# Decoder layer on one core: the expert layers computed for two sequences at a time, and the softmax division moved from VectorE to GpSimd

## What was changed

The expert layers are computed for a pair of sequences, half of the experts at a time: U = n-2 is a half (four experts, both sequences of a pair, 224 columns) in its first three up-projections, and V = n-3 the half in its last up-projection, its gates and its down-projections. Each expert's up-projection now fills parts of two banks, g2 and z. The down-projection has the weights as the stationary side and leaves features by tokens; VectorE adds each half to accT, TensorE turns it back once in a pair, and the last statistics and norm follow for two sequences. The pipeline has one iteration more. In both attentions the un-normalised heads with their softmax sums are copied out of PSUM by ScalarE into the memory of oT, and GpSimd takes the reciprocals (a power of -1) and multiplies; VectorE did both before, from PSUM.

```diff
+FILLS = {
+    "g0": [("A", u) for u in ("qk", "sc0", "sc2", "pt0", "pt2", "pv", "aoT", "k0", "v01")],
+    "g1": [("A", u) for u in ("v", "sc1", "sc3", "pt1", "pt3", "ao", "proj", "k1", "x1T", "q", "v2")],
+    "g2": [("V", "up3"), ("C", "coT"), ("C", "x2T"), ("U", "up0"), ("U", "up1"), ("U", "up2")],
+    "z": [("V", "up3"), ("C", "pv"), ("C", "co"), ("C", "wo"), ("C", "r1"), ("U", "up0"), ("U", "up1"), ("U", "up2")],
+    "y": [("U", "wT"), ("V", "wbcA"), ("V", "wbcB"), ("V", "y"), ("V", "yt"), ("C", "logits")],
+}
...
+class Half(Seq):
+
+
+    def __init__(self, n):
+        super().__init__(n)
+        self.pair, self.first = n // 2, SHARE * (n % 2)
+        self.ends_pair = n % 2 == 1
+        self.slots = slice(2 * (self.pair % 2), 2 * (self.pair % 2) + 2)
...
+def roles(n):
+
+    seq = lambda kind, k: kind(k) if 0 <= k < NB else None
+    return {"A": seq(Seq, n + 1), "B": seq(Seq, n), "C": seq(Seq, n - 1), "D_": seq(Seq, n - 2),
+            "U": seq(Half, n - 2), "V": seq(Half, n - 3)}
...

-
-    fixed = lambda n: Seq(0, n, n % 2) if 0 <= n < NB else None
-    for n in range(-1, NB + 2):
-        iteration(fixed(n + 1), fixed(n), fixed(n - 1), fixed(n - 2))
+    for n in range(-1, NB + 3):
+        iteration(**roles(n))
...
-        x2 = [sb(f"x2_{p}", [T, D]) for p in range(2)]
-        x2T = sb("x2T", [P, DC, T])
+        x2 = sb("x2", [T, D])
+        x2T = sb("x2T", [P, DC, 4, T])
+        accT = sb("accT", [P, DC, PAIR])
...
+            norms = [0]
+
+            def normalize(which, seq, use, ready):
+
+                norms[0] += 1
+                is_drained(pool, which, seq, use)
+                heads = heads_tok.rearrange("p (h v) -> p h v", h=NH)
+                nc.gpsimd.tensor_tensor(rden[:, :], heads[:, :, HD], minus_one[0:T, 0:1].to_broadcast([T, NH]), ALU.pow)\
+                    .then_inc(rden_ready, 1)
+                pool.wait_ge(rden_ready, norms[0])
+                nc.gpsimd.tensor_tensor(att[:, :].rearrange("p (h d) -> p h d", h=NH), heads[:, :, 0:HD],
+                                        rden[:, :].unsqueeze(2).to_broadcast([T, NH, HD]), ALU.mult).then_inc(ready, 1)
+
+            def gate_hidden(V, e):
+
+                if e in (0, SHARE // 2):
+                    pool.wait_ge(silu_h, V.at(2, 1 if e == 0 else 2))
+                is_drained(pool, "y", V, "wbcA" if e < SHARE // 2 else "wbcB")
                 nc.gpsimd.tensor_tensor(hid[:, e, :, :], hid[:, e, :, :],
-                                        gate_bc[:, e, :].unsqueeze(1).to_broadcast([P, HC, T]), ALU.mult)\
+                                        gate_bc[:, e, :].unsqueeze(1).to_broadcast([P, HC, PAIR]), ALU.mult)\
                     .then_inc(gated, 1)
...
                         negate_max(B, s)
+                    if s == 2 and C:
+                        normalize("z", C, "co", att_cross_ready)
+                    if s == 4 and A:
+                        normalize("g1", A, "ao", att_self_ready)
...
-                    if s == 1 and D_:
-                        for e in range(SILU_FIRST):
-                            gate_hidden(D_, e)
-                    if s == 2 and D_:
-                        for e in range(SILU_FIRST, NE):
-                            gate_hidden(D_, e)
+                    if s == 1 and V:
+                        gate_hidden(V, 0)
+                        gate_hidden(V, 1)
+                    if s == 2 and V:
+                        gate_hidden(V, 2)
+                        gate_hidden(V, 3)
...
+            def heads_out(which, seq, use):
+
+                src = banks[which][0]
+                evacuate(which, seq, use, [(heads_tok.rearrange("p (h v) -> p h v", h=NH),
+                                            src[0:T, 0:NH * QUAD].rearrange("p (h v) -> p h v", h=NH)[:, :, 0:HV])])
+
+            def up_out(U, e):
+
                 for c in range(HC):
-                    last = nc.scalar.activation(hid[:, e, c, :], banks[which][0][:, T * c:T * c + T], ACT.Identity, bias=eb1_s[:, e, c:c + 1])
-                last.then_inc(banks[which][3], 1)
-
-            def silu(C, part):
-
-                experts = range(SILU_FIRST) if part == 0 else range(SILU_FIRST, NE)
-                for e in experts[-2:]:
-                    is_drained(act, up_bank(e), C, f"up{e}")
-                cols = hid[:, experts[0]:NE if part else SILU_FIRST, :, :].rearrange("p e c t -> p (e c t)")
+                    which, col = ("g2", "z")[c // 2], PAIR * (c % 2)
+                    if c % 2 == 0:
+                        is_filled(act, which, U, f"up{e}")
+                    last = nc.scalar.activation(hid[:, e, c, :], banks[which][0][:, col:col + PAIR], ACT.Identity,
+                                                bias=eb1_s[:, U.first + e, c:c + 1])
+                    if c % 2:
+                        last.then_inc(banks[which][2], 1)
+
+            def silu(U, part):
+
+                first = SHARE // 2 * part
+                for which in ("g2", "z"):
+                    is_drained(act, which, U, f"up{first + 1}")
+                cols = hid[:, first:first + SHARE // 2, :, :].rearrange("p e c t -> p (e c t)")
                 nc.scalar.activation(cols, cols, ACT.Silu).then_inc(silu_h, 1)
...
                     if s == 1:
-                        if D_:
-                            gates_out(D_, "wbcA")
+                        if V:
+                            gates_out(V, "wbcA")
                         if C:
                             evacuate("z", C, "pv", [(oT[:, :], z_ps[:, 0:HG * T])])
-                        if D_:
-                            gates_out(D_, "wbcB")
+                        if V:
+                            gates_out(V, "wbcB")
                         if B:
                             probs_out(B, 0, 0)
-                        if D_:
-                            silu(D_, 1)
+                        if V:
+                            silu(V, 1)
+                        if C:
+                            heads_out("z", C, "co")
...
                                 last = nc.scalar.activation(r1z[:, c, :], z_ps[:, T * c:T * c + T], ACT.Identity, bias=rb1_s[:, c:c + 1])
                             last.then_inc(z_drained, 1)
-                            act.wait_ge(w_ffn_in, W_FFN_IN)
-                            up_out(C, 0)
                         if A:
                             evacuate("g0", A, "aoT", [(attT[:, :, :], two(g0))])
-                        if C:
-                            up_out(C, 1)
                     if s == 5:
                         if is_first(A):
                             act.wait_ge(w_in, W_IN)
                         if A:
                             keys_out(A, 0)
                             keys_out(A, 1)
-                        if C:
-                            up_out(C, 2)
+                        if U:
+                            act.wait_ge(w_ffn_in, W_FFN_IN)
+                            up_out(U, 0)
...
+                        if U:
+                            silu(U, 0)
+                        if C or U:
...
+                    else:
+                        if B:
+                            probs_out(B, s - 1, 0)
+                        if s == 3 and A:
+                            heads_out("g1", A, "ao")
+                        if B:
+                            probs_out(B, s - 1, 1)
...
-            def normalize(which, seq, use):
-
-                src, _, _, drained = banks[which]
...
-                heads = src[0:T, 0:NH * QUAD].rearrange("p (h v) -> p h v", h=NH)
-                link(nc.vector.reciprocal(rden[:, :], heads[:, :, HD]))
-                nc.vector.tensor_tensor(att[:, :].rearrange("p (h d) -> p h d", h=NH), heads[:, :, 0:HD],
-                                        rden[:, :].unsqueeze(2).to_broadcast([T, NH, HD]), ALU.mult).then_inc(drained, 1)
-
...
+            def combine(V):
+
+                is_filled(dve, "y", V, "y")
+                y = y_ps[:, 0:DC * PAIR].rearrange("p (c t) -> p c t", c=DC)
+                if V.ends_pair:
+                    nc.vector.tensor_tensor(accT[:, :, :], accT[:, :, :], y, ALU.add).then_inc(y_drained, 1)
+                else:
+                    nc.vector.scalar_tensor_tensor(accT[:, :, :], x2T[:, :, V.slots, :].rearrange("p c n t -> p c (n t)"), 2.0, y,
+                                                   ALU.mult, ALU.add).then_inc(y_drained, 1)
+
+            def out_stats(V):
+
+                is_filled(dve, "y", V, "yt")
+                for i in range(2):
+                    link(nc.vector.bn_stats(out_st[:, i, :], y_ps[0:T, D * i:D * i + D]))
+                    last = nc.vector.bn_aggr(out_mv[:, i, :], out_st[:, i, :])
+                last.then_inc(out_stats_ready, 1)
+
+            def out_norm(V):
+
+                dve.wait_ge(out_rstd_ready, V.pair + 1)
+                wait(dve, out_done, 32 * V.pair)
+                for i in range(2):
```

(177 more changed lines are left out.)

160 lines of the change are left out of this document (72 added, 88 removed).

## The computation

```python
x = layernorm(x + attn(x, W_qkv, W_proj, b_proj))            # 16 heads of 16, over 112 tokens

def xattn(x, ctx):                                           # 16 heads of 16, 375 keys
    Q, K, V = heads(x @ Wq.T + bq), heads(ctx @ Wk.T + bk), heads(ctx @ Wv.T + bv)
    topk_scores, topk_indices = jax.lax.top_k(Q @ K.T / 4, 32)
    context = softmax(topk_scores) @ V[topk_indices]
    return context @ Wo.T + bo
x = layernorm(x + xattn(x, ctx))

def ffn(t):                                                  # D = 256, H = 512, 8 experts, top 2
    logits = silu(t @ rw1 + rb1) @ rw2 + rb2
    w = softmax(logits where among its row's top 2, else -inf)
    eh = silu(einsum('td,edh->teh', t, ew1) + eb1)
    eo = einsum('teh,ehd->ted', eh, ew2) + eb2
    return t + einsum('te,ted->td', w, eo)
x = layernorm(x + ffn(x))
```

## Baseline

| | before |
|---|---|
| time, median of 3 runs | 1161.02 us (1154.77 to 1162.39) |
| profiled execution, its own time | 1158.68 us |
| its span in the trace | 1156.6 us |
| TensorE busy (PE) | 1064.4 us, 92% |
| weight loads (PEld, beside PE) | 851.0 us, 74% |
| VectorE busy (DVE) | 1025.6 us, 89% |
| ScalarE busy (ACT) | 798.6 us, 69% |
| GpSimd busy (POOL) | 514.6 us, 44% |
| chain that ended last | DVE 45%, PE 39%, issue 11%, ACT 4% |

### Profiler output for the unedited kernel

The page is one execution under the profiler, slowest core; times in us unless marked ns, Lnnn a source line. Parts: engine busy times, 40 slices in busy tenths (PEclk is TensorE's granted clock), DMA queues, the critical chain, the costliest instruction groups (busy, mean ns, idle before and its releaser), DMA issues.

```text
span 1156.6 us, 25043 instructions
## 1 busy us (share of the span) xinstructions
PE 1064.4 (92%) x8580; PEld 851.0 (74%) x8580; DVE 1025.6 (89%) x3156; ACT 798.6 (69%) x1983; POOL 514.6 (44%) x774
## 2 busy tenths in 40 slices
PE   5677699999999999999999999999999999989797
PEld 4445487877878787877778787877777787777685
DVE  1699999999999999999999999999999999999310
ACT  3344587786968777686968778686868778685632
POOL 2224236363544536353544537354544536344323
PEclk8869699999999999999999999999999999999799
DMA  3070000000000000000000000000000000000000
GB/s 111 22 297 17 1 23 2 26 2 13 16 5 23 1 27 1 27 1 14 15 5 23 2 26 1 17 12 13 16 1 27 1 27 2 6 1 5 1 5 4
DMA packets 11789, 24.26 MB, mean 21 GB/s; under 512 B 2216, under 2 KB 8336, under 8 KB 11408
## 3 DMA queue, kind: packets, MB, share of 16 engines
q1 hardware_dynamic: 11216, 14.26, 4.4%
q10 hardware_dynamic: 448, 8.41, 1.7%
HBM read 20.83 MB, written 1.84 MB: 20 GB/s over the span
## 4 chain that ended last, share of the span: by engine, by line
DVE 45%; PE 39%; issue 11%; ACT 4%; DMA 0%; DVEq 0%; POOL 0%; POOLq 0%; SPq 0%; ACTq 0%
DVE topn L669 17%; DVE left L677 17%; PE y_ps L861 12%; PE z_ps L782 6%; PE g L782 6%; PE s_ps L782 4%; PE t_ps L847 4%; DVE top L663 3%; DVE left L673 2%; PE g L833 2%; DVE nmax_self L687 2%; PE g L875 1%; PE g L798 1%; ACT e_left L441 1%; DVE gate L730 1%
## 5 line engine op out<-in xcount | busy, mean ns | idle before, releaser
L677 DVE MATCH_REPLACE8 left<-topn,left 128x375 f32<-128x375 f32 x672 | 353.3, 533 | 0.0
L669 DVE MAX8 topn<-left 128x8 f32<-128x375 f32 x672 | 344.4, 540 | 3.8
L345 POOL TENSOR_TENSOR e_all<-e_all,e_left 128x375 f32<-128x375 f32 x224 | 216.4, 988 | 96.0 <-ACT e_left L441 95.9
L861 PE MATMUL y_ps<-ew_s,hid 128*112 128x256 f32 x1024 | 238.6, 382 | 0.0
L861 PEld LDWEIGHTS y_ps<-ew_s,hid 128*112 128x112 f32 x1024 | 175.7, 178 | 39.2 <-issue 5.2
L424 ACT ACTIVATE pT<-t_ps 125x384 f32<-125x384 f32 x224 | 113.1, 505 | 104.5 <-PE t_ps L847 102.7
L847 PEld LDWEIGHTS t_ps<-ident,e_all 128*125 128x125 f32 x672 | 98.1, 194 | 83.9 <-issue 70.3
L847 PE MATMUL t_ps<-ident,e_all 128*125 128x128 f32 x672 | 127.5, 300 | 25.8 <-ACT pT L424 17.7
L364 POOL TENSOR_TENSOR hid<-hid,gate_bc 128x448 f32<-128x448 f32 x128 | 141.3, 1137 | 13.1 <-ACT gate_bc L424 13.1
L338 POOL TENSOR_TENSOR nmax<-top,minus_one 128x2 f32<-128x2 f32 x112 | 21.4, 191 | 269.0 <-DVE top L663 267.4
L782 PE MATMUL z_ps<-x2T,ew_s 128*128 128x112 f32 x1024 | 132.2, 285 | 4.7 <-ACT hid L476 4.7
(11 more groups left out here) (131 smaller groups left out, 1479.5 us busy)
## 6 DMA issues: line engine op xcount, KB each, us to landing
ew_s<-in_ew ACTq DMA_DIRECT2D x2, 4096.0 KB
ctxT_s<-in_ctxT SPq DMA_DIRECT2D x16, 375.0 KB, 3.1
x0T<-in_xT SPq DMA_DIRECT2D x16, 112.0 KB, 2.2
x<-in_x SPq DMA_DIRECT2D x16, 112.0 KB, 2.0
out_x<-xo SPq DMA_DIRECT2D x16, 112.0 KB, 1.9
wqkv_s<-in_wqkv SPq DMA_DIRECT2D x1, 512.0 KB, 4.2
wqkv_s<-in_wqkv SPq DMA_DIRECT2D x1, 256.0 KB, 4.4
wproj_s<-in_wproj SPq DMA_DIRECT2D x1, 256.0 KB, 3.0
```

The costliest lines, as they stand in the source:

```text
L345: nc.gpsimd.tensor_tensor(e_all[p][:, j, :], e_all[p][:, j, :], e_left[:, j, :], ALU.subtract)\
L669: found[j] = step(nc.vector.max(topn[:, j, :], left[p][:, j, :]))
L677: ins = nc.vector.match_replace(left[p][:, j, :], topn[:, j, :], left[p][:, j, :], LOWEST)
L861: last = nc.tensor.matmul(y_ps[0:T, 0:D], hid[:, e, c, :], ew2_s[:, e, c, :], start=False, stop=(e == NE - 1 and c == HC - 1))
```

## Timing with the edit

The edit cost 9.2% of the run time.

The changed kernel takes 1278.36 us (median of 4 runs, 1260.67 to 1283.87) against 1160.49 us: 1.092 times the time of before, with a 95% interval of 1.087 to 1.098.

A forecast was written before the change was run, and what follows sets the result against it. The prediction took VectorE to pace the steady part, with TensorE right beside it, and then priced the drain: 1161 - 21 (VectorE) - 7 (idle time) + 20 (drain), about 1153 us, range 1134 to 1174.

The forecast's parts named there:

- VectorE paces the kernel, and a shorter VectorE gives its time back in each iteration: Steady part: VectorE, busy 195.15 of 200 us, sets the pace; about 1.3 us shorter in each of some 16 iterations.
- the forecast's gain of 28 us in the steady part: Steady part: 21 us from a shorter VectorE plus 7 us from its idle time shrinking.
- VectorE loses about 21 us: VectorE, some 16 iterations: division's reciprocal and product go, a costlier 448-column sum comes; about 1.3 us less each, 21 in all.
- TensorE, relieved, only lets VectorE's idle time shrink: Steady part: TensorE saves 3 to 5 us an iteration, so VectorE's idle time shrinks, another 5 to 8 us gained.
- the 3 to 5 us that were forecast: TensorE, each iteration: time saved because up-projections handle twice the columns per weight load.
- The drain pays 20 us: After the last search: a third, mostly serial iteration of some 25 us, less a few from shorter ones before; 20 us more.
- put at about 12 us each: Drain: four down-projections with two sequences take about 12 us, where the last eight took 15.70 us.
- The strongest way to the other side: TensorE clocked lower in stretches or waiting for GpSimd's division: steady gain lost, longer drain stays, 1178 us; slower by over 1%: 0.18.

## Review

### Why the prediction was wrong

The main cause of the measured loss (1.092 times, 107 us): with experts for two sequences, TensorE's expert work comes in half as many pieces, each some 1.7 times as long (3.2 us against 1.9), and three dependent steps of each iteration that had such a piece beside them have none. TensorE, which issues in one fixed order, stands idle there, in one iteration for 1.62, 1.15 and 0.45 us, its granted clock falls to 0.61 over the next 8.2 us, and VectorE waits for scores that come late. Cutting the same work into halves and putting them where the single experts had been brought the whole change from 1268 to 1183 us. What is left is the longer drain, 107 against 77 us, and 6 us ahead of the search, less the 12 us by which the search is then shorter than before.

- **VectorE paces the kernel, and a shorter VectorE gives its time back in each iteration.** This step failed. It was read from a trace in which VectorE was busy for 195 of 200 us, but so was TensorE, and TensorE's work was priced by its length and not by its place. After the change VectorE was busy for only 176 to 180 of 200 us; its waits for scores between 400 and 800 us rose from 3.4 to 39.0 us, and the time from the first to the last search round rose from 1037.9 to 1120.7 us. Once the pieces stood in the old places, that time was 1026 us, 12 us under the one of before: the forecast's gain of 28 us in the steady part was real in kind, of less than half the size, and not there in the change as it was made.
- **VectorE loses about 21 us.** The division's two instructions were 21.6 us of its time (6.8 + 6.8 us of products and 4.0 + 4.0 us of reciprocals), and the new sum over 448 columns took 0.61 us as estimated; the two sums of a pair take 9.8 us against 6.7 for the old residual, so that 18.5 us of the 21 are there. (The term's own rows give 1.2 us an iteration and 19 us, where it says 1.3 and 21.) VectorE's busy time still fell by only 10.2 us, from 1025.6 to 1015.4. The norms of x1 and x2 went from 13.2 to 22.3 us, as told at the end, and the gates' operations gave 7.5 us back; these items do not add up to the 10.2 us, and the rest was not traced.
- **TensorE, relieved, only lets VectorE's idle time shrink.** This is the step that turned the sign. The relief was real: with the pieces cut, half of an expert's projection for two sequences takes 1.69 us, where a whole one for one sequence took 1.95 (up) or 1.89 (down), which over sixteen such pieces is 3.7 us an iteration, within the 3 to 5 us that were forecast. But the time became idle time ahead of dependent steps instead of slack: TensorE's idle share between 400 and 800 us rose from 2.5% to 8.1%, and to 9.2% with the pairs alone (division on VectorE).
- **The drain pays 20 us.** This term was too small. The drain grew by 35 us in the full change, and by 29 us with the division left on VectorE: two halves' down-projections of 14.4 and 14.1 us, put at about 12 us each, stand behind one another where one of 15.7 us stood.
- **The strongest way to the other side: gaps lower TensorE's clock, or it waits for GpSimd's division, 1178 us.** The mechanism was named rightly, as a rival to the forecast. Its price was not: it was counted as a gain that is lost, and no time was worked out for the power. The trace of before had rows for it: a power of one element in each partition took GpSimd 548 ns, where an addition of the same shape took 189 ns. Sixteen elements took 2.90 us. Both parts of the rival came true at once and made each other worse. The division moved alone cost 8 us, with single experts beside it; the pairs alone cost 73 us; both cost 107 us. With the pieces back in the old places GpSimd's division cost 3 us over VectorE's (1183 against 1180 us).

The row of that power between 400 and 800 us, from the trace of the kernel before (in front of the last stroke the busy us and the mean ns of one):

```profile
L332 POOL TENSOR_TENSOR ln_rs<-ln_ve,minus_half 112x1 f32<-112x1 f32 x19 | 10.4, 548 | 1.5
```

How much is the clock and how much the waits: in the stretch after the three waits the granted clock averaged 0.61, that is mostly 1.2 GHz, and the keys' product took 3.47 us instead of 2.69. Matmuls whose results nobody reads, put into these waits (3.65 us of work in the iteration read), made the full change 34 us faster (1234 us), with a mean granted clock over the launch of 0.93 to 0.94 against 0.90 to 0.91, and brought the keys back to 2.69 us. So some 34 us are the clock, about as much as the division adds to the pairs (1268 against 1232 us). The Trainium skill, in "TensorE: Matmul & The Clock Gate", section "Part 1: The HAM clock gate", says that "the default state is throttled, and activity releases the throttle"; the traces agree, with the clock at 1.00 from 400 to 800 us while the waits had work beside them and 0.61 behind the empty ones. With the pairs alone the clock was 0.98 there, so little of what their search lost can be the clock: in that trace the search was 37 us longer, with TensorE idle for 9.2% of the time, and the drain 29 us.

### What to carry to other kernels

Where one in-order engine serves several chains at once, independent work is also what covers the latency of the dependent steps; before batching it, list the waits of that engine that are zero, and which piece of work keeps each of them at zero. If work is merged, cut it again to the old sizes and keep a piece in each of those places. An engine busy for 195 of 200 us beside another as busy leaves no spare room: price a change on both, and look up the price of the new instruction in the nearest row of the engine that gets it.

### What the runs showed of the hardware

GpSimd's power grows with the elements in each partition: 548 ns for 1 element in each of 112 partitions, 708 ns for 2 and 2905 ns for 16, while a product of 16 took 218 ns. The broadcast product of 256 elements took GpSimd 622 ns from SBUF, VectorE 424 ns from PSUM. The Trainium skill ("GPSIMD Engine Reference", section "4.1 Engine selection") puts two-input elementwise work on GpSimd at about twice VectorE's time; here it was 1.47 times.

VectorE's norm of x1, 256 elements from SBUF to SBUF, takes 0.40 us in the steady iterations of the kernel before, and 1.07 us in 14 of the 16 of the full change, where it starts 0.06 us behind a pair of subtractions on GpSimd. The timeline of the full change:

```profile
582.32 1.98 POOL L370 TENSOR_TENSOR e_all<-e_all,e_left 128x375 f32<-128x375 f32 x2 [0.62 <-ACT e_left L493]
582.38 1.07 DVE L793 TENSOR_SCALAR x<-x,ln_mv,ln_rs 112x256 f32<-112x256 f32 x1
```

It ends 1.13 us behind the start of the first subtraction, which takes 0.99 us. Before, it ran beside the same subtractions too, but started 0.73 us behind the first one, and so also ended 1.13 us behind its start. The mean over the norms of x1 and x2 was 412 ns before and 696 ns after: a shift in time between the two engines cost 9.1 us over the kernel. The Trainium skill ("GPSIMD Engine Reference", section "1. Specifications") names VectorE and GpSimd as sharing their SBUF interfaces; that this sharing is the cause here was not tried by a run.
